# Attention scores of a head pair: one head on each half of the array's rows, one PSUM bank a head

### What is the reference?

```python
def _L1_attn_ref(x, Wq, bq, Wk, bk, Wv, bv, Wo, bo, sample_idx):
    B, S, D, H = (4, 512, 256, 16)
    HD = D // H
    SAMPLING_FACTOR = 5.0
    batch, seq_len, d_model = x.shape
    scale = math.sqrt(HD)
    u = max(1, min(seq_len, int(SAMPLING_FACTOR * math.log(seq_len + 1))))
    ...
    Q = proj(Wq, bq)
    K = proj(Wk, bk)
    V = proj(Wv, bv)
    K_sample = K[:, :, sample_idx, :]
    scores_sample = jnp.einsum('bhsd,bhud->bhsu', Q, K_sample) / scale
    M = scores_sample.max(axis=-1) - scores_sample.mean(axis=-1)
    _, top_idx = jax.lax.top_k(M, u)
    Q_reduce = jnp.take_along_axis(Q, top_idx[..., None], axis=2)
    attn_scores = jnp.einsum('bhud,bhsd->bhus', Q_reduce, K) / scale
    attn_probs = jax.nn.softmax(attn_scores, axis=-1)
    context = jnp.einsum('bhus,bhsd->bhud', attn_probs, V)
    ...
...
    x = x + _L0_conv_ref(_gn(x), L0_conv_W, L0_conv_b)
    t = _to_tokens(x)
    t = t + _L1_attn_ref(_ln_t(t), ...)
    t = t + _L1_ffn_ref(_ln_t(t), ...)
    x = _from_tokens(t, x)
```

### Which lines change?

Each head of a pair gets 64 rows of the array (`tile_position`), for its queries and its keys, without zeros. A unit is now two matmuls of 512 columns, each into its own PSUM bank, instead of four of 256. TensorE signals once a unit, and waits for VectorE's maximum of the unit two before, head by head; the relu reads the second halves of both banks after both matmuls. The buffer of the relu's results has four places instead of two. The stacks are filled by 16 smaller copies instead of 12, and the clearing of the key stacks goes. The three tuples of placed units are changed in some entries.

```diff
--- before.py
+++ after.py
@@ -566,9 +566,9 @@
         eng.wait_ge(signal, count)
 
 
-PE_UNITS = (0, 0, 0, 0, 0, 1, 4, 9, 1, 1, 1, 1, 2, 2, 1, 1, 1, 1, 1, 3, 1, 1, 2, 0, 2, 2, 1, 1, 1, 1, 2, 2, 0, 2, 1, 1, 2, 2, 2, 0, 1, 1, 2, 0, 4)
-ACT_UNITS = (0, 0, 0, 5, 9, 1, 2, 1, 2, 3, 0, 1, 1, 3, 3, 0, 1, 1, 3, 3, 0, 1, 1, 3, 2, 0, 1, 2, 3, 2, 6, 1, 3)
-DVE_UNITS = (0, 0, 0, 0, 0, 1, 3, 1, 9, 1, 1, 2, 4, 1, 1, 4, 2, 1, 1, 2, 4, 1, 1, 2, 4, 0, 1, 3, 4, 1, 1, 1, 1, 2, 0, 4)
+PE_UNITS = (0, 0, 0, 0, 0, 1, 3, 9, 2, 1, 1, 2, 1, 2, 1, 1, 1, 1, 1, 3, 1, 1, 2, 0, 2, 2, 1, 1, 1, 1, 2, 2, 0, 2, 1, 1, 2, 2, 2, 0, 1, 1, 2, 0, 4)
+ACT_UNITS = (0, 0, 0, 4, 9, 2, 2, 1, 2, 3, 0, 1, 1, 3, 3, 0, 1, 1, 3, 3, 0, 1, 1, 3, 2, 0, 1, 4, 1, 2, 6, 1, 3)
+DVE_UNITS = (0, 0, 0, 0, 0, 1, 3, 0, 9, 2, 1, 2, 4, 1, 0, 5, 2, 1, 1, 2, 4, 0, 2, 2, 4, 0, 3, 1, 4, 1, 1, 1, 1, 2, 0, 4)
 for placed in (PE_UNITS, ACT_UNITS, DVE_UNITS):
     assert sum(placed) == UNITS
 
@@ -635,8 +635,8 @@
         row_next = sb("row_next", [P, HALVES + C])
 
         q_st = sb("q_st", [P, STACKS, T], F32R)
-        k_st = sb("k_st", [P, STACKS, 2, SAMPLES], F32R)
-        gain = sb("gain", [P, 2, 2, HALF])
+        k_st = sb("k_st", [P, STACKS, SAMPLES], F32R)
+        gain = sb("gain", [P, 4, 2, HALF])
         mx = sb("mx", [P, TILES, HEADS])
         meanT = sb("meanT", [HEADS, T])
 
@@ -701,7 +701,6 @@
         kv_in = sem("kv_in")
         mean_pe = sem("mean_pe")
         mean_ok = sem("mean_ok")
-        g_pe = sem("g_pe")
         s_pe = sem("s_pe")
         s_gain = sem("s_gain")
         s_max = sem("s_max")
@@ -792,7 +791,7 @@
         N_CONST = 15
         w_raw = {"q": w_q[:, :, :], "k": kT_next[:, 0, 0:HALVES * C].rearrange("p (k n) -> p k n", k=HALVES),
                  "v": kT_next[:, 1, 0:HALVES * C].rearrange("p (k n) -> p k n", k=HALVES)}
-        STACK_DMAS = 12
+        STACK_DMAS = 16
         HOTS = 2 * NC
 
         block = ctx.enter_context(nc.Block())
@@ -829,14 +828,14 @@
                     sp.sem_inc(passed["sp"], 1)
 
                 await_count(sp, s_pe, UNITS * f + TILES * (hp - STACKS + 1) if later(f) or hp >= STACKS else 0)
-                for t in range(4):
-                    q = q_hi if t < 2 else q_lo
-                    sp.dma_start(q_st[32 * t:32 * t + 32, s, :].bitcast(F32), q[32 * r:32 * r + 32, half, :].bitcast(F32)
-                                 ).then_inc(stack_in[s], 16)
-                    part = ks_lo if t % 2 else ks_hi
-                    for j in range(2):
-                        sp.dma_start(k_st[32 * t + HD * j:32 * t + HD * j + HD, s, j, :].bitcast(F32),
-                                     part[32 * r + HD * j:32 * r + HD * j + HD, half, :].bitcast(F32)
+                for j in range(2):
+                    for t in range(4):
+                        row, head = 4 * HD * j + HD * t, 32 * r + HD * j
+                        q = q_hi if t < 2 else q_lo
+                        sp.dma_start(q_st[row:row + HD, s, :].bitcast(F32), q[head:head + HD, half, :].bitcast(F32)
+                                     ).then_inc(stack_in[s], 16)
+                        part = ks_lo if t % 2 else ks_hi
+                        sp.dma_start(k_st[row:row + HD, s, :].bitcast(F32), part[head:head + HD, half, :].bitcast(F32)
                                      ).then_inc(stack_in[s], 16)
 
             def store(k):
@@ -1036,12 +1035,11 @@
 
                 for u in range(first, first + count):
                     n = UNITS * f + u
-                    act.wait_ge(g_pe, n + 1)
-                    if later(f) or u >= 2:
-
-                        act.wait_ge(s_max, n - 1)
-                    act.activation(gain[:, u % 2].rearrange("p a s -> p (a s)"), ps_sc[:, u % 2, 1, :], ACT.Relu
-                                   ).then_inc(s_gain, 1)
+                    act.wait_ge(s_pe, n + 1)
+                    if later(f) or u >= 4:
+
+                        act.wait_ge(s_max, 2 * (n - 3))
+                    act.activation(gain[:, u % 4], ps_sc[:, u % 2, :, HALF:2 * HALF], ACT.Relu).then_inc(s_gain, 1)
 
             def rows_turned(k, c):
                 n, u = CHUNKS[c][0], NC * k + c
@@ -1145,7 +1143,6 @@
 
         @block.vector
         def _(dve):
-            dve.memset(k_st[:, :, :, :].bitcast(F32), 0.0)
             dve.memset(d_hi[TWICE:, NC - 1, :].bitcast(F32), 0.0)
             dve.memset(hot[TWICE:, :, NC - 1, :].bitcast(F32), 0.0).then_inc(prep, 1)
             dve.memset(first_row[:, :], 0.0).then_inc(base_ok, 1)
@@ -1250,10 +1247,10 @@
                     dve.wait_ge(s_pe, n + 1)
                     dve.sem_inc(passed["vec"], 1)
                     for j in range(2):
-                        ins = dve.tensor_tensor_reduce(gain[:, u % 2, j, :], ps_sc[:, u % 2, 0, HALF * j:HALF * j + HALF],
-                                                       gain[:, u % 2, j, :], 1.0, NEG, ALU.add, ALU.max,
+                        ins = dve.tensor_tensor_reduce(gain[:, u % 4, j, :], ps_sc[:, u % 2, j, 0:HALF],
+                                                       gain[:, u % 4, j, :], 1.0, NEG, ALU.add, ALU.max,
                                                        mx[:, i, 2 * hp + j:2 * hp + j + 1])
-                    ins.then_inc(s_max, 1)
+                        ins.then_inc(s_max, 1)
 
             def criterion(k):
 
@@ -1536,16 +1533,16 @@
                     if i == 0:
                         pe.wait_ge(stack_in[s], 16 * STACK_DMAS * (2 * f + hp // STACKS + 1))
 
-                    for part, used, done in ((1, s_gain, g_pe), (0, s_max, s_pe)):
+                    for j in range(2):
                         if later(f) or u >= 2:
-                            pe.wait_ge(used, n - 1)
-                        for j in range(2):
-                            ins = pe.matmul(ps_sc[:, u % 2, part, HALF * j:HALF * j + HALF], q_st[:, s, P * i:P * i + P],
-                                            k_st[:, s, j, HALF * part:HALF * part + HALF], start=True, stop=True)
-                        ins.then_inc(done, 1)
+                            pe.wait_ge(s_max, 2 * (n - 2) + j + 1)
+                        rows = slice(4 * HD * j, 4 * HD * (j + 1))
+                        ins = pe.matmul(ps_sc[:, u % 2, j, :], q_st[rows, s, P * i:P * i + P], k_st[rows, s, :],
+                                        start=True, stop=True, tile_position=(4 * HD * j, 0))
+                    ins.then_inc(s_pe, 1)
 
             def turn_maxima(k):
-                pe.wait_ge(s_max, UNITS * (k + 1))
+                pe.wait_ge(s_max, 2 * UNITS * (k + 1))
                 for i in range(TILES):
                     ins = pe.transpose(ps_m[:, P * i:P * i + P], mx[:, i, :], ident[:, :])
                 ins.then_inc(mT_pe, 1)
```

### What did one profiled run look like?

How to read it: one execution, slowest core, us unless ns; L and a number is a source line. 1 busy time by engine, 2 the same in 40 slices (tenths; PEclk the granted TensorE clock), 3 DMA queues, 4 the chain that set the end, 5 groups by cost and what they waited for, 6 DMA issues and landing times. The chain is left out here.

```text
span 3535.5 us, 67580 instructions
## 1 busy us (share of the span) xinstructions
PE 3034.9 (86%) x21008; PEld 2436.0 (69%) x21008; DVE 2138.2 (60%) x7608; ACT 1670.6 (47%) x3061; POOL 675.7 (19%) x632
## 2 busy tenths in 40 slices
PE   7995888988889888888898988888856999968999
PEld 3443667767667676676676767767734888857888
DVE  4653776576676766766657666676644666553443
ACT  2553554544545545545455453553523555512433
POOL 4881021120220202202112021120220000042000
PEclk9997998889999989998888888888977899988999
DMA  5984433233342333333424233232304544234433
GB/s 166 279 263 131 111 97 101 84 87 87 80 115 79 97 90 93 88 86 79 111 71 95 77 82 104 79 90 65 90 31 135 184 125 126 88 93 115 155 124 108
DMA packets 277043, 385.20 MB, mean 109 GB/s; under 512 B 42704, under 2 KB 213856, under 8 KB 272736
## 3 DMA queue, kind: packets, MB, share of 16 engines
q1 hardware_dynamic: 266336, 358.76, 35.3%
q0 software_dynamic: 10496, 24.13, 2.8%
HBM read 149.75 MB, written 96.67 MB: 70 GB/s over the span
## 5 line engine op out<-in xcount | busy, mean ns | idle before, releaser
L1253 DVE CUSTOM_DVE_ANT_0 a_gain<-a_ps_sc,a_gain 128x256 f32<-128x256 f32 x2048 | 770.1, 422 | 342.8 <-ACT a_gain L1043 221.7
L1543 PE MATMUL a_ps_sc<-a_k_st,a_q_st 128*128 128x256 f32 x4096 | 816.9, 334 | 143.0 <-DVE a_mx L1253 113.4
L1043 ACT ACTIVATE a_gain<-a_ps_sc 128x512 f32<-128x512 f32 x1024 | 595.0, 598 | 510.4 <-PE a_ps_sc L1543 410.1
L1543 PEld LDWEIGHTS a_ps_sc<-a_k_st,a_q_st 128*128 128x128 f32 x4096 | 627.3, 212 | 288.1 <-DVE a_mx L1253 183.5
L913 POOL DMA_INDIRECT a_xr<-xn_tok,a_pick_row x80 | 77.6, 970 | 1703.8 <-DVE a_pick_row L1296 1612.4
L1610 PEld LDWEIGHTS a_ps_w<-a_probT,a_v_tok 128*128 128x128 f32 x1536 | 213.5, 223 | 16.2 <-issue 15.5
L426 PE MATMUL f_ps_conv<-f_pad,f_w_all 32*32 32x512 f32 x4608 | 212.2, 627 | 10.7 <-DMA f_bias_t<-conv_b 9.4
L1610 PE MATMUL a_ps_w<-a_probT,a_v_tok 128*128 128x128 f32 (+1 forms) x1536 | 219.7, 307 | 0.5 <-ACT a_probT L1074 0.5
L1588 PE MATMUL a_ps_w<-a_kT,a_q_bd 128*128 128x512 f32 (+1 forms) x384 | 195.9, 642 | 10.3 <-DVE a_q_bd L1306 7.1
L931 POOL TENSOR_SCALAR a_hot<-a_iota,a_pick_f 128x256 fp32r<-128x256 f32 (+1 forms) x160 | 180.4, 1142 | 1.4
L1253 DVE DVE_READ_ACCUMULATOR2_ANT a_mx<- 128x1 f32 x2048 | 170.1, 83 | 0.0
(11 more groups left out here) (277 smaller groups left out, 6683.7 us busy)
## 6 DMA issues: line engine op xcount, KB each, us to landing
a_q_st<-a_q_hi SPq DMA_DIRECT2D x256, 128.0 KB, 2.3
a_q_st<-a_q_lo SPq DMA_DIRECT2D x256, 128.0 KB, 2.3
f_xin<-x SPq DMA_DIRECT2D x32, 512.0 KB, 8.3
f_xres<-x SPq DMA_DIRECT2D x64, 256.0 KB, 4.8
t_tok<-f_t_sb SPq DMA_DIRECT2D x16, 1024.0 KB, 7.8
xn_tok<-f_xn_sb SPq DMA_DIRECT2D x16, 1024.0 KB, 4.5
a_xn<-xn_tok SPq DMA_DIRECT2D x16, 1024.0 KB, 6.1
a_k_st<-a_ks_hi SPq DMA_DIRECT2D x512, 32.0 KB, 2.0
```

Source lines behind the costliest of these rows:

```text
L1043: act.activation(gain[:, u % 2].rearrange("p a s -> p (a s)"), ps_sc[:, u % 2, 1, :], ACT.Relu).then_inc(s_gain, 1)
L1253: ins = dve.tensor_tensor_reduce(gain[:, u % 2, j, :], ps_sc[:, u % 2, 0, HALF * j:HALF * j + HALF], gain[:, u % 2, j, :], 1.0, NEG, ALU.a ...
L1543: ins = pe.matmul(ps_sc[:, u % 2, part, HALF * j:HALF * j + HALF], q_st[:, s, P * i:P * i + P], k_st[:, s, j, HALF * part:HALF * part + HA ...
```

### What were the times without the change?

| | before |
|---|---|
| median of 3 runs | 3530.02 us (3521.44 to 3563.09) |
| profiled execution: time, span | 3537.24 us, 3535.5 us |
| TensorE matmul busy | 3034.9 us (86%) |
| TensorE weight loads busy | 2436.0 us (69%) |
| VectorE busy | 2138.2 us (60%) |
| ScalarE busy | 1670.6 us (47%) |
| mean granted TensorE clock | 0.9 |

### What was expected?

TensorE was taken to set the pace, VectorE's handshake second. A net 6 to 7 us a pass, 100 in all, less some 10 for the first 64 units, gave 3,530 - 95, about 3,435 us, range 3,350 to 3,540.

### Faster or slower?

Slower: a run takes 8.6% more time than it did.

The kernel after takes 3832.38 us, median of 4 runs (3826.83 to 3837.71), against 3534.47 us (4 runs, 3521.44 to 3563.09) for the kernel before beside it: a ratio of 1.086, 95% interval 1.081 to 1.091. It is slower by 298 us, where 3,435 us was forecast.

What follows compares the result with a forecast made beforehand.

Steps and rivals of the forecast that it cites:

- TensorE sets the pace, so less work for it shortens the pass: Attention loop, 1500 to 2500 us: TensorE fullest, 435 us busy of the first 500, VectorE 328, ScalarE 245; VectorE's handshake second.
- What the waits cost: Both banks wait for VectorE: burst units 1.1 us against 0.85 to 0.9, 3 us a pass; first 64 units some 10.
- The pair overlaps, as forecast: Unit matmuls: two heads in separate row halves and banks overlap, so a unit takes 0.4 to 0.45 us, not 0.81.
- the convolution's 32 x 32 tiles: Evidence for overlap: the convolution's 4,608 matmuls of mean 627 ns fill only 212 us.
- 22 to 25: Attention loop: us less TensorE work a pass from the shorter units, not all of it shortening the pass.
- 15 to 20 units: Units in bursts in each attention pass, losing 3 us; the 45 between other work could save 17, a bit over half taken.
- 6 to 7 us a pass: Net gain in each of fifteen attention passes, 100 us in all, before the first 64 units give back some 10.
- The rival that was named: Pairs do not overlap, bursts take 1.2 us, sync queue's 16 copies a stack hold units back: about 3,600 us; slower 0.10.

### Why was the prediction wrong?

The forecast was 3,435 us; measured were 3832.38 us, 8.6% more than before.

**The main cause.** TensorE got less work and took longer for it, as its granted clock fell. "At full clock" below is time weighted with the granted clock, so that it counts work. In a pass of the attention loop TensorE's work, counted so, fell from 109.7 us (41.7 for the units, 68.0 for the rest) to 104.0 (30.1 and 73.9), but took 137.4 us instead of 124.1, because the clock over the pass fell from 0.89 to 0.76; idle time rose by another 4 us. A pass in the middle of the loop grew from 143.8 to 161.3 us, and the fifteen passes make 268 of the 298 us. Two parts of the change bring this about, each shown by a run. The first are the new waits (TensorE gets both banks back only from VectorE's maximum, and the relu waits for the whole unit): put alone into the kernel before, they took it from 3548 to 3805 us; with the whole change but the row tiles and their copies it took 3714 us against 3538. The second is the 64-row form: with it and its smaller copies the last 118 us come on top, and where a unit was a single matmul of 512 columns and the copies were the same, 64-row instead of full-array took 3938 us instead of 3714 (one run each).

**"TensorE sets the pace, so less work for it shortens the pass" was the step that failed.** It was read from busy shares, 435 of 500 us. With half of the unit's matmuls left out of the kernel before, a pass had 14 us less TensorE work at full clock, and the kernel took 3579 us instead of 3548 (one run). The lower clock, 0.81 instead of 0.89, took back 9 of the 14 us, so that busy time fell by only 5.4, and idle time rose by 6.8. With the new waits and full-array matmuls, one matmul a unit took 3713.76 us and two took 3714.12. Issuing every 64-row matmul of the kernel after twice added 35 us (one run), where the added work at full clock is 15.6 us a pass, 234 in fifteen passes. A busy share of 87% was thus no measure of what less work would save: part of it was time at half clock, and the clock fell as work was taken away.

**What the waits cost was under-sized.** The forecast saw that VectorE now frees both banks and that the relu waits for the whole unit. It put a unit in a burst at 1.1 us instead of 0.85 to 0.9, 3 us a pass, and the first image's 64 units at some 10 us in all. That sum took the clock as unchanged. In the first image the burst of 64 units went from 57.0 to 79.6 us, 23 us more. In a stretch of 4 us near its beginning TensorE was busy 3.36 us before and 2.07 after; before, the clock stayed at 1.00, after, it fell to 0.50. Each 64-row matmul then took 0.79 us instead of 0.39, and a unit 1.28 us instead of the 1.1. The waits alone in the kernel before did the same to that burst: clock 0.52, 93.9 us. In the loop a pass with the waits alone grew by 14.9 us (143.8 to 158.7): 7.0 us of idle time on TensorE, and 7.8 us more busy time for work that, at full clock, was 1.3 us less, with the clock down from 0.89 to 0.82. The lower clock thus about doubled the price of the waits. The Trainium skill, "TensorE: Matmul & The Clock Gate", Part 1, says that the throttled state is the default and activity releases it; the runs agree in direction: with half of the unit's matmuls left out of the kernel before the clock in 1500 to 2500 us was 0.82 instead of 0.88, and with every unit matmul of the kernel after issued twice 0.84 instead of 0.75.

**The pair overlaps, as forecast, but a unit did not fall to 0.40 to 0.45 us.** The forecast took the overlap from the convolution's 32 x 32 tiles. At full clock the pair takes 0.42 us from its start to the next start, so the likeness held. Over the pass a unit is 0.47 us at full clock and 0.67 us in fact, since much of it runs at half clock (30.1 us of work take 42.6). What was left out, without a price, is the change between forms: at full clock the unit starts 0.50 us later behind the four 128-row matmuls of the row scores, and 0.28 us later behind the sixteen context matmuls of 128 columns, than a full-array unit does. In a pass the other work grows by 5.9 us at full clock (68.0 to 73.9), half of the 11.6 us that the units save. The Trainium skill, "TensorEngine Tiling (Array Packing)", Key Properties, says that changing the tiling mode drains TensorE; the trace agrees, with 1.92 against 1.42 us from the start of the row scores to the unit. The convolution's row hardly shows this price: its 4,608 matmuls stand in 64 stretches of 8 to 184, so that the form changes seldom.

**Some sums of the forecast were loosely rounded.** Units of 0.40 to 0.45 us instead of 0.81 save 23 to 26 us in 64, where 22 to 25 stands; 15 to 20 units that lose 0.2 to 0.25 us each lose 3 to 5 us, where 3 stands; 6 to 7 us a pass less 10 us once is 80 to 95 us in all, of which the upper end was taken. None of this comes near the 397 us between forecast and measurement.

**The rival that was named did not occur as told.** It wanted pairs without overlap and the sync queue, with 16 copies a stack instead of 12, holding units back; then about 3,600 us. The pairs do overlap, and the idle time before the unit matmuls in 1500 to 2500 us, 81.9 us, ends with VectorE's maximum for 75.5 us and never with a copy. Its time was too low as well: the kernel was slower for other reasons. Where the units are placed does not matter: with the places of before the kernel after takes 3823 us.

**What stays open.** The new waits are two, TensorE's for the maximum and the relu's for the whole unit, and were not tried apart. Alone they cost 257 us, but together with 512-column matmuls, head-by-head release, the relu over two banks and new places 176 us; which of these gives 80 us back was not tried either. The first image's burst shows the same order, 93.9 against 82.4 us, with the clock near half in both. How the 225 us of the 64-row form divide between the changes of form and the lower clock is known only in outline: at full clock the work grew by 3.9 us a pass, the pass by 14.6. What a change in the number and size of the copies costs by itself was not measured.

### What carries over to other kernels?

When one engine is 85% busy with short waits around it, try the gain by leaving work out before restructuring: here half of the unit's matmuls left out saved nothing. Add up a TensorE saving together with the clock that will be granted after it, and not at the present mean. Do not buy shorter matmuls with longer waits: here they were paid twice, as idle time and as a slower clock. Look first at a stretch where the units stand alone: the first image's burst, 57.0 to 79.6 us with the clock from 1.00 to 0.50, showed in one place what the pass blurs. Before you set row tiles between full-array matmuls, count the changes of form: pairs set one or two at a time gave back in them half of what they saved.

### What did the runs show of the hardware that was not expected?

In this kernel more work was almost free: issuing every unit matmul twice raised the clock in 1500 to 2500 us from 0.75 to 0.84 and the time by 0.9% only.

A like busy share went with either clock. In the first image's burst TensorE was busy 46.21 of 57 us at 1.00 before, and 50.66 of 60 us at 0.50 after, where each matmul takes longer.

With one 64-row matmul a unit the clock in 1500 to 2500 us was 0.73, with one full-array matmul of the same 512 columns 0.80. The changes of form differ too between the two, so it is not shown that the form itself lowers the clock.

In the kernel after nine passes in a row took 163.8 to 163.9 us each, and with every unit matmul issued twice eleven took 163.7 to 164.2, though the inner passes of the kernel before vary between 139.7 and 149.4 us. Why was not tried.
